# One reduction for the absolute maximum of the feed-forward units, and scaling and rounding of two blocks at a time

**Profile.** How to read it: one execution, slowest core, us unless ns; L and a number is a source line. 1 busy time by engine, 2 the same in 40 slices (tenths; PEclk the granted TensorE clock), 3 DMA queues, 4 the chain that set the end, 5 groups by cost and what they waited for, 6 DMA issues and landing times.

```text
span 150.5 us, 3639 instructions; the slowest of 8 cores (148.0 to 150.5 us)
## 1 busy us (share of the span) xinstructions
PE 127.8 (85%) x1294; PEld 94.0 (62%) x1294; DVE 99.8 (66%) x338; ACT 97.8 (65%) x254; POOL 60.8 (40%) x107
## 2 busy tenths in 40 slices
PE   0497899879999999999999999999887896598720
PEld 0236899736789955898856998638663672273310
DVE  0205370630769406997457999997799999969980
ACT  5256759949744786544996999245974529868413
POOL 0494000492332694250564094123565548004231
PEclk9999999999999999999999999999999559869996
DMA  6598991000000000000000000000000000000011
GB/s 105 217 251 229 360 320 67 0 0 4 0 4 2 0 0 4 2 4 0 4 0 0 4 2 0 7 0 4 0 0 0 4 0 2 0 0 2 1 69 70
DMA packets 2277, 6.55 MB, mean 44 GB/s; under 512 B 258, under 2 KB 1026, under 8 KB 2132
## 3 DMA queue, kind: packets, MB, share of 16 engines
q1 hardware_dynamic: 2260, 6.33, 13.9%
HBM read 5.81 MB, written 0.52 MB: 42 GB/s over the span
## 4 chain that ended last, share of the span: by engine, by line
PE 58%; DVE 15%; ACT 9%; DMA 9%; issue 3%; SPq 2%; POOL 1%; POOLq 0%; ACTq 0%; DVEq 0%
DMA P<-in_wb 9%; PE pIdle L1600 2%; PE pP L1758 2%; PE pM L1758 2%; DVE fa L1228 2%; ACT P L665 2%; PE pC L1758 2%; SPq L393 2%; DVE u L1276 2%; PE pP L1623 1%; PE pP L1784 1%; PE pP L1743 1%; PE pDEC L1758 1%; PE pA L1771 1%; PE pDEC L1623 1%
## 5 line engine op out<-in xcount | busy, mean ns | idle before, releaser
L1600 PE MATMUL pIdle<-warm_src 128*128 128x512 bf16 x64 | 19.9, 454 | 0.0
L1600 PEld LDWEIGHTS pIdle<-warm_src 128*128 128x128 bf16 x64 | 7.2, 115 | 7.3 <-issue 3.5
L435 POOL TENSOR_TENSOR rs_c<-rs_c,half_pow 128x2 f32<-128x2 f32 (+1 forms) x15 | 10.5, 702 | 1.2
L483 POOL TENSOR_TENSOR Yg<-yd,gT 128x512 f32<-128x512 f32 x4 | 5.1, 1286 | 13.0 <-DVE yd L1100 13.0
L434 POOL TENSOR_SCALAR rs_c<-mv_c 128x2 f32<-128x2 f32 (+1 forms) x15 | 3.2, 216 | 16.1 <-DVE mv_c L1131 15.6
L998 DVE TENSOR_SCALAR xs<-x_s,rstd_a 128x128 f32<-128x128 f32 x8 | 2.4, 429 | 10.5 <-POOL rstd_a L435 10.5
L511 POOL TENSOR_TENSOR fa<-h_taps,fa 128x252 f32<-128x252 f32 x8 | 5.4, 677 | 8.5 <-ACT h_taps L772 8.1
L806 ACT ACTIVATE x_s<-xs,shift_d,rs_d 128x128 f32<-128x128 f32 x8 | 3.4, 484 | 6.0 <-DVE shift_d L1321 6.0
L464 POOL TENSOR_SCALAR later_s<-later_s,w_scale 128x512 f32<-128x512 f32 x2 | 1.5, 738 | 14.2 <-DVE w_scale L1045 14.2
L665 ACT ACTIVATE P<-pP 128x512 f32<-128x512 f32 x9 | 5.4, 602 | 2.6 <-PE pP L1625 2.6
L475 POOL TENSOR_SCALAR vT<-vT 128x256 f32<-128x256 f32 x8 | 3.4, 426 | 8.7 <-ACT vT L693 8.7
(11 more groups left out here) (527 smaller groups left out, 492.2 us busy)
## 6 DMA issues: line engine op xcount, KB each, us to landing
later_s<-in_later SPq DMA_DIRECT2D x1, 1417.5 KB, 17.2
P<-in_wc SPq DMA_DIRECT2D x2, 512.0 KB, 9.5
P<-in_wb SPq DMA_DIRECT2D x2, 512.0 KB, 11.4
bf_s<-in_bf SPq DMA_DIRECT2D x1, 544.0 KB, 14.5
ctxT<-in_ctx_t SPq DMA_DIRECT2D x1, 512.0 KB, 17.9
out_x<-x_s SPq DMA_DIRECT2D x4, 128.0 KB, 1.9
x_s<-in_x SPq DMA_DIRECT2D x1, 384.0 KB, 6.5
wvg<-in_w_vg SPq DMA_DIRECT2D x1, 256.0 KB, 5.8
```

The costliest lines, as they stand in the source:

```text
L435: return pool.tensor_tensor(dst, dst, half_pow[:, 0:dst.shape[-1]], ALU.pow)
L483: pool.tensor_tensor(Yg[n % 2][:, :, :], yd[:, :, :], gT[n % 2][:, :, :], ALU.mult).then_inc(Yg_ready.sem, 1)
L1600: pe.matmul(idle_bank[:, :], warm_src[:, 0:1].broadcast_to([128, 128]), warm_src[:, 0:1].broadcast_to([128, 512]), start=True, stop=True)
```

**Starting point.**

| what | value |
|---|---|
| time, median of 3 runs (lowest to highest) | 154.87 us (153.04 to 156.4) |
| time of the profiled execution, and its slowest core's span | 152.32 us, 150.5 us |
| busy in the span: TensorE, VectorE, ScalarE, GpSimd | 127.8, 99.8, 97.8, 60.8 us |
| VectorE busy at 80 to 104 us, TensorE busy | 22.48 us, 24.00 us |
| VectorE busy at 118 to 130 us | 11.79 us |
| ScalarE's 16 absolute values (line 800) | 6.4 us, 418 ns each |
| shares of the chain that ended last: TensorE, VectorE, ScalarE | 58%, 15%, 9% |

**Reference program.**

```python
def act_quant(x):
    scale = 127.0 / jnp.clip(jnp.max(jnp.abs(x), axis=-1, keepdims=True), 1e-05)
    return jnp.clip(jnp.round(x * scale), -128, 127) / scale

def bit_linear(x, w):
    xq = x + jax.lax.stop_gradient(act_quant(x) - x)
    wq = w + jax.lax.stop_gradient(weight_quant(w) - w)
    return jnp.einsum('bsd,hd->bsh', xq, wq)

h = bit_linear(x, w1)                       # 128 -> 512
h = depthwise_conv1d(h.transpose(0, 2, 1), conv_w, conv_b).transpose(0, 2, 1)
h = jax.nn.silu(h)
return bit_linear(h, w2)                    # 512 -> 128
```

**Modification.** ScalarE's absolute values go; one VectorE instruction reduces over the four blocks with the absolute value taken on the way in, once all four blocks of u are there. Scaling and rounding take two blocks (512 columns) in an instruction, with the scale's row read twice by a broadcast. The buffers fa and u are released by the semaphores that this leaves. The lists of calls of all four engines are laid in another order throughout; of those only the end of VectorE's is shown.

```diff
-            def hidden_abs(d, c):
-
-                act.wait_ge(u_ready[c].sem, u_ready[c].at(d))
-                act.activation(flat(fa[:, c, :, :]), u[d % 2][:, c, :], ACT.Abs).then_inc(abs_ready[c].sem, 1)
...
-                    act.wait_ge(hm_ready.sem, hm_ready.at(d - 1, max(c, 1)))
+                    act.wait_ge(u_ready[c].sem, u_ready[c].at(d - 1))
...
-            def hidden_max(d, c):
-
-                for new in (0, 1) if c == 1 else (c,):
-                    dve.wait_ge(abs_ready[new].sem, abs_ready[new].at(d))
-                if c > 1:
-                    dve.wait_ge(hm_ready.sem, hm_ready.at(d, c - 1))
-                elif d:
+            def hidden_max(d):
+
+                for c in range(FB):
+                    dve.wait_ge(u_ready[c].sem, u_ready[c].at(d))
+                if d:
 
                     bank_of["MAX", d - 1].wait(dve, ("MAX", d - 1))
-                dve.tensor_tensor(hm[:, :], flat(fa[:, 0, :, :]) if c == 1 else hm[:, :], flat(fa[:, c, :, :]), ALU.max)\
+                dve.tensor_reduce(hm[:, :], u[d % 2][:, :, :].rearrange("p c w -> p w c"), AX.X, ALU.max, apply_absolute_value=True)\
                    .then_inc(hm_ready.sem, 1)
...
-            def hidden_scaled(d, c):
-                bank = bank_of["SCALE", d]
+            def hidden_scaled(d, k):
+                bank, two = bank_of["SCALE", d], slice(2 * k, 2 * k + 2)
                 bank.wait(dve, ("SCALE", d))
-                ins = dve.tensor_tensor(u[d % 2][:, c, :], u[d % 2][:, c, :], bank.t[:, 0:W], ALU.mult)
-                if c < FB - 1:
+                scale = bank.t[:, 0:W].unsqueeze(1).broadcast_to([128, 2, W])
+                ins = dve.tensor_tensor(u[d % 2][:, two, :], u[d % 2][:, two, :], scale, ALU.mult)
+                if k == 0:
...
-            def hidden_round(d, c):
+            def hidden_round(d, k):
...
-                dve.tensor_scalar(qi[:, c, :], u[d % 2][:, c, :], MAGIC, MAGIC, ALU.add, ALU.subtract).then_inc(qi_ready[c].sem, 1)
+                dve.tensor_scalar(qi[:, two, :], u[d % 2][:, two, :], MAGIC, MAGIC, ALU.add, ALU.subtract).then_inc(qi_ready[k].sem, 1)
...
+            output_scale(2)
             hidden_scaled(2, 0)
+            hidden_max(3)
             hidden_scaled(2, 1)
+            hidden_largest(3)
+            hidden_step(3)
+            hidden_step_inverse(3)
             hidden_round(2, 1)
             hidden_round(2, 0)
...
             hidden_scaled(3, 0)
             hidden_scaled(3, 1)
+            hidden_round(3, 0)
+            last_sum(2)
             hidden_round(3, 1)
...
```

More of the change, by code:

```diff
@@ L345, in build @@
         C3a, C3b = (Chain(f"C3_{t}", last, range(t, t + 1), sem, C_STEPS) for t in range(NT))
-        f_base, f_tap, f_tanh, u_ready, abs_ready = (
-            [sig(f"{n}{c}") for c in range(FB)] for n in ("f_base", "f_tap", "f_tanh", "u_ready", "abs_ready"))
+        f_base, f_tap, f_tanh, u_ready = (
+            [sig(f"{n}{c}") for c in range(FB)] for n in ("f_base", "f_tap", "f_tanh", "u_ready"))
         f_taps = sig("f_taps")
-        hm_ready, scaled, qi_ready = sig("hm_ready", FB - 1), sig("scaled", FB - 1), [sig(f"qi_ready{c}") for c in range(FB)]
+        hm_ready, scaled, qi_ready = sig("hm_ready"), sig("scaled"), [sig(f"qi_ready{k}") for k in range(2)]
         ud_ready, us_ready, um_ready, st3_ready, mv3_ready, rs3_ready, shift_ready = (
@@ L520, in _ @@
             setup()
+            clear_values(0)
+            clear_values(1)
             rms_rsqrt(0)
-            clear_values(0)
-            split_xn(0)
             projections_low()
             clear_weights()
+            split_xn(0)
             rms_rsqrt(1)
@@ L868, in _ @@
             copy_weights(C0)
+            decay_exp(1, 3)
             decay_exp(1, 2)
             second_sum(C0)
-            decay_exp(1, 3)
             place_v(1)
-            copy_p(2, 3)
             conv_bias(2, 0)
             conv_bias(2, 1)
+            copy_p(2, 3)
+            copy_p(2, 1)
             copy_p(2, 0)
-            copy_p(2, 5)
             copy_p(2, 2)
             copy_out(C1)
-            copy_p(2, 1)
+            copy_p(2, 5)
             copy_memory_values(C1)
-            copy_xq_hi(0)
+            conv_bias(3, 0)
             value_tanh(2, 0)
             value_tanh(2, 1)
+            copy_xq_hi(0)
             copy_p(2, 4)
+            copy_p(2, 6)
             copy_p(2, 7)
-            copy_p(2, 6)
             ffn_bias(0, 0)
             decay_exp(2, 1)
-            conv_bias(3, 0)
             gate_tanh(2)
+            place_v(2)
+            ffn_tanh(0, 0)
             decay_exp(2, 0)
-            ffn_tanh(0, 0)
-            place_v(2)
+            value_tanh(3, 0)
+            ffn_bias(0, 1)
             decay_exp(2, 3)
-            ffn_bias(0, 1)
             decay_exp(2, 2)
             copy_x1T(C1)
+            ffn_tanh(0, 1)
             conv_bias(3, 1)
-            ffn_tanh(0, 1)
             copy_p(3, 1)
-            hidden_abs(0, 0)
-            value_tanh(3, 0)
             attention_exp(C1)
             ffn_bias(0, 3)
+            copy_p(3, 0)
             copy_weights(C1)
             ffn_bias(0, 2)
+            ffn_tanh(0, 3)
             value_tanh(3, 1)
-            copy_p(3, 0)
             second_sum(C1)
+            copy_p(3, 7)
+            copy_p(3, 3)
             ffn_tanh(0, 2)
-            ffn_tanh(0, 3)
-            hidden_abs(0, 1)
+            gate_tanh(3)
             copy_p(3, 2)
-            hidden_abs(0, 2)
             copy_p(3, 5)
-            copy_p(3, 3)
-            hidden_abs(0, 3)
             copy_out(C2)
-            gate_tanh(3)
-            copy_p(3, 7)
             copy_p(3, 4)
             copy_p(3, 6)
+            copy_memory_values(C2)
             decay_exp(3, 0)
-            copy_memory_values(C2)
-            decay_exp(3, 1)
             place_v(3)
             decay_exp(3, 2)
+            decay_exp(3, 1)
             decay_exp(3, 3)
@@ L1280, in hidden_scaled @@
                     bank.done(ins)
-            def hidden_round(d, c):
-                bank = bank_of["SCALE", d]
-                if c < FB - 1:
-                    dve.wait_ge(scaled.sem, scaled.at(d, c + 1))
+            def hidden_round(d, k):
+                bank, two = bank_of["SCALE", d], slice(2 * k, 2 * k + 2)
+                if k == 0:
+                    dve.wait_ge(scaled.sem, scaled.at(d))
                 else:
@@ L1324, in _ @@
             rms_apply(0)
+            rms_apply(1)
             rms_apply(2)
-            rms_apply(1)
+            conv_tap(0, 1, 1)
+            rms_apply(3)
+            head_low(0)
             conv_tap(0, 0, 1)
             conv_tap(0, 0, 2)
-            rms_apply(3)
-            head_low(0)
-            conv_tap(0, 1, 1)
             conv_tap(0, 0, 3)
+            head_low(1)
             head_low(2)
-            head_low(1)
             head_low(3)
             conv_tap(0, 1, 2)
+            weight_products()
             conv_tap(0, 1, 3)
-            weight_products()
             bias_products()
@@ L1368, in _ @@
             norm_mean(C0, 2)
+            decayed(1, 2)
+            decayed(1, 3)
             centred(C0)
-            decayed(1, 2)
+            conv_tap(2, 0, 1)
             attention_added(C0)
+            add_skip(1)
             norm_stats(C0, 3)
             norm_mean(C0, 3)
-            decayed(1, 3)
-            conv_tap(2, 0, 1)
-            add_skip(1)
+            conv_tap(2, 1, 1)
+            conv_tap(2, 1, 2)
             conv_tap(2, 0, 2)
             conv_tap(2, 0, 3)
-            conv_tap(2, 1, 1)
-            conv_tap(2, 1, 2)
             conv_tap(2, 1, 3)
@@ L1388, in _ @@
             memory_decay(C1)
+            conv_tap(3, 0, 1)
+            conv_tap(3, 0, 2)
             xq_low(0)
+            conv_tap(3, 0, 3)
             first_sum(C1)
             norm_stats(C1, 1)
+            gate_silu(2)
+            decayed(2, 0)
             norm_mean(C1, 1)
[L1393 to L1396, removed]
             decayed(2, 1)
             first_apply(C1)
-            conv_tap(3, 0, 3)
+            decayed(2, 3)
             ffn_tap(0, 1, 0)
             ffn_tap(0, 1, 1)
-            decayed(2, 3)
             decayed(2, 2)
+            ffn_silu(0, 1)
             score_maximum(C1)
-            ffn_silu(0, 1)
             conv_tap(3, 1, 1)
@@ L1409, in _ @@
             add_skip(2)
-            weight_sum_inverse(C1)
             ffn_tap(0, 3, 0)
+            ffn_tap(0, 3, 1)
             ffn_tap(0, 2, 0)
             ffn_tap(0, 2, 1)
-            ffn_tap(0, 3, 1)
+            weight_sum_inverse(C1)
             norm_stats(C1, 2)
             norm_mean(C1, 2)
+            centred(C1)
             ffn_silu(0, 2)
             ffn_silu(0, 3)
-            hidden_max(0, 1)
-            hidden_max(0, 2)
-            centred(C1)
-            hidden_max(0, 3)
+            hidden_max(0)
             attention_added(C1)
-            hidden_largest(0)
+            gate_silu(3)
             norm_stats(C1, 3)
```

(147 more changed lines are left out.)

189 lines of the change are left out of this document (70 added, 119 removed).

**Predicted.** TensorE was taken to bound the kernel up to about 104 us, mostly VectorE behind that. Costlier reduction against cheaper pairs gave 0.4 us less, fewer waits perhaps 0.5 us, the order nothing: 154.0 us, range 151.3 to 157.0 us.

**After the run.** New time over old: 1.0216, so slower.

| | kernel before | changed kernel |
|---|---|---|
| all executions, median of 5 | 156.4 us | 156.6 us |
| ratio of the times (95% interval) | 1 | 1.0216 (1.0165 to 1.0268) |
| slowest core of the profiled execution | 150.5 us | 154.8 us |
| median of its eight cores | 149.05 us | 153.2 us |

The change made the kernel 2.2% slower, some 3.3 us. That it is slower is clear of the interval; whether by more than 2% is not.

The account below looks back on a forecast made before the run.

Parts of the forecast that it names:

- the length of the reduction: VectorE, once a batch: one reduction over 1,024 columns takes 1.29 us and costs 0.2 us more than three maxima.
- The way to slower: VectorE's reduction: values 1,024 bytes apart double a column's cost, 1.2 us a batch, three on the chain, 158.3 us; slower by over 2%: 0.13.
- the limit up to about 104 us: Start to about 104 us: TensorE bounds the kernel; VectorE's own time counts only from there on.
- The prediction's sum: VectorE, reduction against pairs of scalings and roundings: about 0.1 us a batch less, 0.4 us in all.
- fewer waits: Between dependent short steps: fewer waits may give another 0.5 us.
- Scaling and rounding in pairs: VectorE, two blocks an instruction: scaling gives back 0.05 to 0.1 us, rounding 0.06 us, each twice a batch.
- The new order of calls: All engines: effect can't be summed; allowed a microsecond or two either way and called nothing.
- ScalarE's 16 absolute values: ScalarE: loses 6.4 us of work, nearly all off the chain.

**Why the prediction was wrong.**

The prediction was 154.0 us, 0.9 us under the kernel before, with a range of 151.3 to 157.0 us and one chance in eight of more than 2% slower. The measured ratio is 1.0216, some 3.3 us slower. On the 154.87 us from which the prediction set out that is 158.2 us, outside its range.

- **Main cause.** The change is slower because its one reduction over the four blocks takes 1.926 us and holds VectorE for 1.82 us (until its next step starts), where the three maxima before held it for about 1.01 us, and because VectorE's steps are on the path there. With three plain maxima (the absolute value left out) in its place and all else of the change kept, the kernel took 0.9976 of the time before; with the reduction alone put into the kernel before it took 1.0295; and with the same reduction reading adjacent columns (1.22 us, and a wrong maximum) it took 151.8 and 153.0 us beside 151.9 to 153.8 us of the kernel before.
- **The step that failed** is the length of the reduction. The prediction put it at 1.29 us, from two reductions of 256 and 128 adjacent columns at 1.14 ns a column. For adjacent columns that was near (1.22 us measured). The change reads its four values from four places 1,024 bytes apart, and that costs 1.68 ns a column in place of 1.05. The form had to be priced, not only the count.
- **The way to slower was named**, and it is the one that came: the four values lie 1,024 bytes apart, a column then costs more. It was put at twice the price and 158.3 us, as the strongest case and not the likeliest. A reduction took 0.64 us over the forecast, half of the 1.2 us of that sentence. That 158.3 us stands so near to 158.2 us is luck: half the price, but on four reductions and not three, each of which cost the kernel more than its own length. The sum itself is a little off too: three times 1.2 us on 154.87 us make 158.5 us.
- **What a reduction costs the kernel was also too small.** The prediction took TensorE alone for the limit up to about 104 us, and in its way to slower it put three of the four reductions on the path. All four are. From the start of the first reduction, at about 92 us, to GpSimd's gating of the last batch the changed kernel took 14.37 us and the one with adjacent columns 13.63 us, although TensorE was busy for 11.88 of the 12 us from 92 to 104 us on core 5 of the changed kernel.
- **Against the kernel with adjacent columns**, the time from the start of the first reduction on is 4.1 us longer: 0.73 us up to the second reduction, 0.69 us up to the third at equal clock, 1.09 us up to the fourth, 0.7 us behind it, and some 0.9 us that go with TensorE's clock. This last part is the median of 17.2 us between the second and the third reduction less the 16.34 us of the one core that kept its clock there. On core 5 TensorE waits 0.86 us for the second reduction in place of 0.17 and then 1.28 us for ScalarE as in the other kernel; its granted clock is 0.57 in place of 1.00 (the lower level, 1.2 GHz, for most of the stretch, in place of 2.4), and VectorE waits 1.03 us that it had not. The clock was below 0.8 there on seven cores in place of two. It was lower on four cores of the kernel before too, so what the change adds by the clock is not settled, and that the longer wait lowers it is likely and not shown. The medians of the cores of the two profiled executions, 153.2 and 148.25 us, lie 4.95 us apart, of which 0.8 us was there at the start of the first reduction, ahead of anything in which the two kernels differ (medians 92.1 and 91.3 us).
- **The prediction's sum with the lengths as measured**: the reduction adds 0.81 us a batch (1.82 less 1.01), the pairs give back 0.24 us, which makes 2.3 us in four batches. That is an estimate from the timelines; the measured 3.3 us hold another microsecond. That it lies in the waits between the engines, as above, is likely and was not measured against the kernel before. The 0.5 us that the prediction hoped for from fewer waits no run shows.
- **The Trainium skill** bears on this. Its page "VectorE: DVE Perf Modes", section "Rules for kernel authors", says of `tensor_reduce` on a hot path: "Expect 1×". For adjacent columns the trace agrees: 1.05 ns a column, about what an elementwise step costs (0.421 us for 256 columns, 0.684 us for 512). For four distant places it does not, with 1.68 ns. Its page "SBUF — State Buffer", section "SBUF: two separate sides", says that SBUF is read in lines of 16 bytes, that at least two hits a line are needed for full bandwidth, and that every access that crosses to a new line pays. By that rule four float32 columns in a row are free and blocks far apart are not: the traces agree for four adjacent (1.22 us) and four distant places (1.93 us). They do not agree for two distant places, which read 512 columns in 0.693 us, at full rate, and there the measurement decides.
- **Scaling and rounding in pairs** came out as forecast. A scaling of two blocks advances VectorE by 0.60 us and a rounding of two by 0.34 us, against 0.66 and 0.40 us for two single ones. The prediction had read 0.72 us for the two scalings, because it took a third of the 1.08 us of three steps, in which the end of the last one overlaps the next instruction; they start 0.33 us apart. That is 0.24 us a batch (four times 0.06), 1.0 us in all. With the pairs split up again, the kernel with three maxima took 1.0053 in place of 0.9976 of the time before, 1.2 us, though the intervals overlap a little.
- **The new order of calls** was taken as nothing. With three maxima and single blocks, which leaves the order and the missing absolute values of ScalarE, the kernel took 1.0053 (1.001 to 1.0096) of the time before, 0.8 us. Its three maxima stand directly behind one another, which alone adds 0.25 us of VectorE a batch. So the order costs at most one per cent and is not the cause.
- **ScalarE's 16 absolute values** (6.4 us of its time) were called nearly all off the path. Nothing speaks against it: where they were gone and the maximum was short, the kernel was within 0.5% of the one before. No run took them out alone.

**What to carry to other kernels.**

Merging two short VectorE steps saved only their fixed part, here 0.06 us a merged pair; it pays if the merged instruction reads its columns at the old rate. Before a reduction over the middle axis of a tile is put in the place of elementwise steps, look at how many distant places it reads in turn: two were read at full rate here, four cost 60% more a column. Do not take an engine to be off the path because another one is busy nearly throughout: a longer VectorE step cost the kernel its full length here while TensorE was busy for 11.88 of 12 us. A longer instruction also moves the steps behind it against those of the other engines, and the waits and collisions that come of it add to its own length.

**What was not expected of the hardware.**

- A reduction over two blocks 1,024 bytes apart reads 512 columns in 0.693 us, one over four places in 1.035 us (512 bytes apart) to 1.065 us (1,024 bytes), and three places lie near the full rate (1.040 us for 768 columns). Eight places are like four (1.890 us for 1,024 columns). Why the step comes between two and four places was not found out.
- The number of results, 256 or 4, and the absolute value cost nothing that can be seen (1.220 and 1.211 us; 1.947 us without the absolute value, 1.926 with).
- Between the third and the fourth reduction the kernel with distant places is 1.09 us longer on every core, of which the reduction itself is 0.70. A step on 128 x 2 numbers (shift_d) takes 0.58 us there in place of 0.16. GpSimd's step on 128 x 252 numbers is what differs beside it. On core 5 of the changed kernel:

```profile
136.95 1.43 POOL L511 TENSOR_TENSOR fa<-h_taps,fa 128x252 f32<-128x252 f32 x2
137.02 0.58 DVE L1299 SCALAR_TENSOR_TENSOR shift_d<-mv_d,rs_d 128x2 f32<-128x2 f32 x1
```

and on core 5 of the kernel with adjacent columns:

```profile
132.67 0.16 DVE L1299 SCALAR_TENSOR_TENSOR shift_d<-mv_d,rs_d 128x2 f32<-128x2 f32 x1
133.18 1.43 POOL L511 TENSOR_TENSOR fa<-h_taps,fa 128x252 f32<-128x252 f32 x2 [0.54 <-ACT h_taps L772]
```

On all eight cores of the changed kernel the first of GpSimd's two steps starts 0.07 us ahead of shift_d and ends together with it (within 0.02 us); with adjacent columns it starts after shift_d has ended. The kernel whose four batches took adjacent columns, one result a block, the four distant places and two blocks has the long form in the third batch: there shift_d takes 0.58 us on the seven cores on which GpSimd starts 0.07 us ahead of it, and 0.16 us on the one on which GpSimd starts 0.06 us behind it. So shift_d waits while GpSimd's step runs, if that step came first, and the longer reduction moved the two together. On that one core the stretch was 6.12 us in place of 6.33 us, so the collision explains at least 0.2 us of the 0.39 us beyond the reduction's own; the rest stays open.
